# Channel attention with the values folded into the attention matrix, and blank products in the second step

## The diff under test

Since y = att (Wv x + bv), the transposed y is the transpose of x (with a row of ones) times B = Wv' att', where Wv' is the value weights with their bias. Once, in step 0, TensorE transposes the value weights into `wvt_s`. In each step, ScalarE copies x in the order in which y wants its positions (`xp_sb`) in the place where it evicted the values. After the token scores (in step 0 between the two halves of the next image's queries) TensorE forms B in four products of 192 columns, ScalarE evicts it to `b_sb`, and four products give y. The second half of the token attention's values (`values(1)`) comes ahead of y. In the second step 24 and 16 blank products (128 columns, zeros) are put around the turned tokens. The next image's load waits for `y_mm` in place of `v_mm`.

```diff
...
@@ -44,7 +44,7 @@
 H_EXP, W_EXP = 10, 14
 EXPONENT = 0x7F800000
 FC_EXP = 5
-WARM_A = 32
+WARM_A, WARM_H, WARM_T = 32, 24, 16
 WARM_L1 = (36, 14, 4, 14)
 TINY = 1e-15
 ROOT_EXP = 64
@@ -176,7 +176,8 @@
         xtm = sb("xtm", [P, 2, T, C])
         early = sb("early", [P, T * 2 * C + T * HW])
         qk_sb = early[:, 0:T * 2 * C].rearrange("p (t c) -> p t c", t=T)
-        v_sb = sb("v_sb", [CH, 2, 2 * P])
+        xp_sb = sb("xp_sb", [CB, 2, 2 * P])
+        wvt_s, b_sb = wq_s, wv_s
         att_sb = sb("att_sb", [CH, 2, C])
         att_nm = sb("att_nm", [CH, 2])
         att_sum = sb("att_sum", [CH, 2])
@@ -270,7 +271,7 @@
         o_dst = sb("o_dst", [P, RING], I32)
 
         ps = [ctx.enter_context(nc.psum_tensor(f"ps{i}", [P, 512], F32)) for i in range(8)]
-        B_QK, B_HT, B_V, B_U, B_LOG, B_SC, B_ATT = (ps[0], ps[1]), ps[2], ps[3], ps[4], ps[5], ps[6], ps[7]
+        B_QK, B_HT, B_B, B_U, B_LOG, B_SC, B_ATT = (ps[0], ps[1]), ps[2], ps[3], ps[4], ps[5], ps[6], ps[7]
         B_H2T, B_Z, B_Y, B_PT, B_WO, B_OUT, B_RT = ps[0], ps[1], ps[2], ps[3], ps[5], ps[6], ps[7]
         B_FC, B_PR, B_XT = ((ps[0], ps[1]), (ps[2], ps[3])), (ps[4], ps[5]), ps[7]
         B_H2T_LAST, B_RT_NEXT, B_RT_LAST = ps[6], ps[5][:, 384:], ps[6][:, 384:]
@@ -397,7 +398,7 @@
             def next_x(im):
 
                 nxt = Image(im.n + 1, 1 - im.p, None)
-                sp.wait_ge(S["v_mm"], im.n)
+                sp.wait_ge(S["y_mm"], im.n)
                 sp.wait_ge(S["t1_ok"], im.n)
                 load_x(nxt)
 
@@ -625,6 +626,8 @@
                 copy(mt_s[:, :, :], bank(B_MT, CB, 2, C + 1), L1_SCALE).then_inc(S["prep_ev"], 1)
                 act.wait_ge(S["prep_mm"], 2)
                 copy(nv_s[:, :, :], bank(B_NV, CB, 2, C)).then_inc(S["prep_ev"], 1)
+                act.wait_ge(S["wvt_mm"], 1)
+                copy(wvt_s[:, :, :], bank(B_B, CH, 2, C + 1)).then_inc(S["wvt_ev"], 1)
 
             def squares(im, layer, a, b):
 
@@ -639,6 +642,11 @@
 
                 act.wait_ge(S["qk_mm"], 2 * l0.n + 1)
                 copy(qk_sb[:, 0, :], B_QK[0][:, 0:2 * C], L0_SCALE).then_inc(S["qk_ev_a"], 1)
+
+            def values_mixed(l0):
+
+                act.wait_ge(S["b_mm"], l0.n + 1)
+                copy(b_sb[:, :, :], bank(B_B, CB, 2, C)).then_inc(S["b_ev"], 1)
 
             def measure(l0):
 
@@ -686,11 +694,12 @@
                     copy(hT_sb[:, :, :], bank(B_HT, CB, 2, HW)).then_inc(S["hT_ev"], 1)
                     larger_fc(l1)
                 if l0 is not None:
-                    act.wait_ge(S["v_mm"], l0.n + 1)
-                    for d in range(2):
-                        last = copy(v_sb[:, d, :].rearrange("d (r b a) -> d r b a", r=2, b=2),
-                                    bank(B_V, CH, 2, HW)[:, d, :].rearrange("d (a b r) -> d r b a", b=2, r=2))
-                    last.then_inc(S["v_ev"], 1)
+                    act.wait_ge(X_CM_IN[l0.p], 16 * (l0.k + 1))
+                    act.wait_ge(S["y_mm"], l0.n)
+                    for k, rows in enumerate((CH, CB)):
+                        last = copy(xp_sb[0:rows, k, :].rearrange("k (r b a) -> k r b a", r=2, b=2),
+                                    xcm[0:rows, l0.p, k, :].rearrange("k (a b r) -> k r b a", b=2, r=2))
+                    last.then_inc(S["xp_ok"], 1)
                 if l1 is not None and steady:
                     larger_rest(l1)
                 if second:
@@ -708,6 +717,8 @@
                 if l1 is not None:
                     act.wait_ge(S["u_mm"], l1.n + 1)
                     copy(u_sb[:, :, :], bank(B_U, CB, 2, HW)).then_inc(S["u_ev"], 1)
+                if l0 is not None and not steady:
+                    values_mixed(l0)
                 if second:
                     act.wait_ge(S["sc_ok"], l1.n + 1)
                     larger_fc(l1)
@@ -1273,10 +1285,19 @@
 
                 return two(bank(B_Z, P, T, C)[:, t, :], hT_sb[:, :, t * P:(t + 1) * P], nv_s)
 
-            def queries(l0):
+            def values_mixed(l0):
+
+                pe.wait_ge(S["wvt_ev"], 1)
+                pe.wait_ge(S["attT_ev"], l0.n + 1)
+                for c in range(2):
+                    for d in range(2):
+                        last = mm(bank(B_B, CB, 2, C)[:, c, :], wvt_s[:, d, c * CH:c * CH + CB], attT_sb[:, d, :], start=d == 0, stop=d == 1)
+                last.then_inc(S["b_mm"], 1)
+
+            def queries(l0, some=range(T)):
 
                 pe.wait_ge(X_CM_IN[l0.p], 16 * (l0.k + 1))
-                for t in range(T):
+                for t in some:
                     two(B_QK[t][:, 0:2 * C], xcm[:, l0.p, :, t * P:(t + 1) * P], wqk_s).then_inc(S["qk_mm"], 1)
 
             def tokens_turned(l1):
@@ -1320,11 +1341,12 @@
                     tokens_turned(l1)
                 if prepare is not None:
                     pe.wait_ge(S["w_v_in"], 32)
+                    pe.wait_ge(S["ident_ok"], 1)
+                    for d in range(2):
+                        for c, rows in enumerate((CH, CB)):
+                            last = tr(bank(B_B, CH, 2, C + 1)[:, d, c * CH:c * CH + rows], wv_s[0:rows, c, d * CH:(d + 1) * CH], ident[0:rows, 0:rows])
+                    last.then_inc(S["wvt_mm"], 1)
                 if l0 is not None:
-                    for d in range(2):
-                        last = two(bank(B_V, CH, 2, HW)[:, d, :], wv_s[:, :, d * CH:(d + 1) * CH], xcm[:, l0.p, :, :])
-                    last.then_inc(S["v_mm"], 1)
-
                     pe.wait_ge(S["qk_ev_a"], l0.n + 1)
                     pe.wait_ge(S["qk_ev_d"], l0.n + 1)
                     if second:
@@ -1334,10 +1356,12 @@
                             last = mm(bank(B_LOG, CH, 2, C)[:, c, :], qk_sb[:, t, c * CH:(c + 1) * CH], qk_sb[:, t, C:2 * C], start=t == 0, stop=t == T - 1)
                     last.then_inc(S["log_mm"], 1)
                 if second:
+                    warm_up(WARM_H)
                     tokens_turned(l1)
                     pe.wait_ge(S["wr_steps"], 1)
                     mm(B_SUM[:, SUM_AT + 4:SUM_AT + 5], ones_f[:, :], wr_maxp[:, :], start=True, stop=True).then_inc(S["wr_mm"], 1)
                     sums(l1)
+                    warm_up(WARM_T)
                 if prepare is not None:
                     prepare()
                 if l1 is not None and l0 is None:
@@ -1358,7 +1382,9 @@
                             last = tr(bank(B_ATT, CH, 2, C)[:, d, c * CH:(c + 1) * CH], att_sb[:, c, d * CH:(d + 1) * CH], ident[0:CH, 0:CH])
                     last.then_inc(S["att_mm"], 1)
                 if prepare is not None:
-                    queries(image(0, 1))
+                    queries(image(0, 1), (0,))
+                    values_mixed(l0)
+                    queries(image(0, 1), (1,))
                 if l1 is not None:
                     if l0 is None:
                         warm_up(WARM_L1[2], B_WO)
@@ -1368,24 +1394,24 @@
                     for t in range(T):
                         last = two(bank(B_SC, P, T, HW)[:, t, :], u_sb[:, :, t * P:(t + 1) * P], hT_sb)
                     last.then_inc(S["sc_mm"], 1)
+                if l0 is not None and prepare is None:
+                    values_mixed(l0)
                 if rt is not None:
                     norm_rows_turned(rt, B_H2T)
+                if l1 is not None:
+                    values(1).then_inc(S["z_mm"], 1)
                 if l0 is not None:
 
-                    pe.wait_ge(S["v_ev"], l0.n + 1)
-                    pe.wait_ge(S["attT_ev"], l0.n + 1)
+                    pe.wait_ge(S["xp_ok"], l0.n + 1)
+                    pe.wait_ge(S["b_ev"], l0.n + 1)
                     for r in range(2):
-                        for d in range(2):
-                            last = mm(bank(B_Y, P, 2, C)[:, r, :], v_sb[:, d, r * P:(r + 1) * P], attT_sb[:, d, :], start=d == 0, stop=d == 1)
+                        for k, rows in enumerate((CH, CB)):
+                            last = mm(bank(B_Y, P, 2, C)[:, r, :], xp_sb[0:rows, k, r * P:(r + 1) * P], b_sb[0:rows, k, :], start=k == 0, stop=k == 1)
                     last.then_inc(S["y_mm"], 1)
-                if l1 is not None and l0 is None:
-                    values(1).then_inc(S["z_mm"], 1)
                 b_rt = B_RT_NEXT if l0 is None else B_RT
                 if rt is not None:
                     routes(rt, b_rt)
                 if l1 is not None:
-                    if l0 is not None:
-                        values(1).then_inc(S["z_mm"], 1)
                     pe.wait_ge(S["p_exp"], l1.n + 1)
                     for t in range(T):
                         for s in range(T):
```

More of the change, by code:

```diff
@@ L73 @@
 spare_in dummy_in pad_in wsq_ok wsum_mm wsum_ev mg_ok pw_ok sc_ok whi_ok wlo_ok xbias_ok base_ok
-qk_mm v_mm log_mm att_mm y_mm wo_mm ht_mm u_mm z_mm sc_mm pt_mm out_mm h2t_mm rl_mm rank_mm prep_mm
-qk_ev_a qk_ev_d v_ev att_exp att_max att_rs att_norm attT_ev y_ev_a y_ev_d t1_ok st1_ok mv1_ok rstd1_ok h_ok
```

(2 more changed lines are left out.)

## The program it belongs to

```python
# x: (8, 192, 256), one matrix of channels by positions for each image
q = einsum('dc,nci->ndi', Wq, xf) + bq
k = einsum('dc,nci->ndi', Wk, xf) + bk
v = einsum('dc,nci->ndi', Wv, xf) + bv
logits = einsum('nci,ndi->ncd', q * scale, k * scale)
att = softmax(logits, axis=2)
y = einsum('ncd,ndi->nci', att, v)
y = swapaxes(y, 1, 2).reshape(n, c, h, w)
out = einsum('dc,nchw->ndhw', Wo, y) + bo
x = x + out
t = tokens(x)
t = t + attention(layernorm(t))
t = t + experts(layernorm(t))        # top 2 of 8, gelu
```

## The kernel as it stood

| | |
|---|---|
| median of 3 runs | 321.51 us (320.7 to 322.51) |
| the profiled execution: its time / its span | 321.45 us / 319.6 us |
| mean granted TensorE clock | 0.971 |
| PE busy | 289.2 us (90%) |
| DVE busy | 238.4 us (75%) |
| ACT busy | 215.0 us (67%) |
| POOL busy | 140.6 us (44%) |

### Its profile

The page is one execution under the profiler, slowest core; times in us unless marked ns, Lnnn a source line. Parts: engine busy times, 40 slices in busy tenths (PEclk is TensorE's granted clock), DMA queues, the critical chain, the costliest instruction groups (busy, mean ns, idle before and its releaser), DMA issues.

```text
span 319.6 us, 9860 instructions
## 1 busy us (share of the span) xinstructions
PE 289.2 (90%) x2949; PEld 257.7 (81%) x2950; DVE 238.4 (75%) x793; ACT 215.0 (67%) x473; POOL 140.6 (44%) x152
## 2 busy tenths in 40 slices
PE   8987999999999999999878876999999999999920
PEld 6766978787787978788668876999999999999920
DVE  3245688888879797898978997587887887878730
ACT  2357569686768769686488654677787787777710
POOL 5000030172634546271757563433645654645451
PEclk9997899999999999999999999899999999999995
DMA  6994172709173553501232453333443434344231
GB/s 176 338 293 135 16 280 61 236 29 282 49 242 93 163 182 92 205 34 40 64 88 67 87 121 70 52 54 49 62 62 53 71 51 66 56 56 55 27 38 12
DMA packets 25132, 33.63 MB, mean 105 GB/s; under 512 B 3088, under 2 KB 22324, under 8 KB 24084
## 3 DMA queue, kind: packets, MB, share of 16 engines
q1 hardware_dynamic: 17956, 26.33, 27.6%
q0 software_dynamic: 7152, 7.02, 14.9%
HBM read 23.16 MB, written 10.17 MB: 104 GB/s over the span
## 4 chain that ended last, share of the span: by engine, by line
PE 57%; DVE 17%; DMA 6%; issue 6%; ACT 4%; POOL 3%; SPq 3%; POOLq 1%; DVEq 1%; ACTq 0%
PE ps L1441 16%; PE ps L1451 14%; PE ps L1224 7%; PE ps L1225 6%; DMA raw<-w_ffn 4%; PE ps L1379 3%; DMA out<-o_sb,o_dst 2%; DVE st L803 2%; PE ps L1310 2%; POOL h_sb L562 2%; PE ps L1402 2%; DVE raw L1176 1%; PE ps L1403 1%; PE ps L1416 1%; PE ps L1358 1%
## 5 line engine op out<-in xcount | busy, mean ns | idle before, releaser
L593 POOL DMA_INDIRECT out<-o_sb,o_dst x39 | 69.6, 1786 | 65.2 <-DMA out<-o_sb,o_dst 35.8
L1441 PE MATMUL ps<-xt_sb,raw 128*128 128x128 f16 x1170 | 72.5, 220 | 6.0 <-DVE raw L940 6.0
L1441 PEld LDWEIGHTS ps<-xt_sb,raw 128*128 128x128 f16 x1170 | 67.4, 98 | 6.9 <-ACT xt_sb L612 3.9
L1451 PE MATMUL ps<-w_hi,raw 128*128 x468 | 62.7, 248 | 2.2 <-DVE raw L1176 2.2
L768 ACT ACTIVATE raw<-ps,inv_fc 128x512 f32<-128x512 f32 x78 | 41.1, 577 | 34.3 <-PE ps L1441 34.3
L1176 DVE SCALAR_TENSOR_TENSOR raw<-raw,g_sc 128x512 f16<-128x512 f32 x78 | 44.7, 613 | 23.3 <-ACT raw L773 23.3
L1451 PE MATMUL ps<-w_lo,raw 128*128 x234 | 58.0, 248 | 0.0
L773 ACT ACTIVATE raw<-raw,g_sc 128x512 f16<-128x512 f32 x78 | 43.5, 611 | 0.0
L1451 PEld LDWEIGHTS ps<-w_hi,raw 128*128 128x128 f16 x468 | 39.2, 99 | 4.4 <-issue 2.5
L542 POOL DMA_INDIRECT xrows<-pay,dst x32 | 34.1, 1065 | 12.7 <-issue 12.7
L636 ACT ACTIVATE w_hi<-raw,w_sc 128x768 f32 (+3 forms) x32 | 31.9, 1008 | 4.9 <-DVE w_sc L854 4.9
(11 more groups left out here) (220 smaller groups left out, 575.1 us busy)
## 6 DMA issues: line engine op xcount, KB each, us to landing
raw<-w_ffn SPq DMA_DIRECT2D x8, 1344.0 KB, 7.1
early<-xrows SPq DMA_DIRECT2D x39, 97.0 KB, 1.9
raw<-w_ffn SPq DMA_DIRECT2D x8, 384.0 KB, 4.9
xcm<-x_cm SPq DMA_DIRECT2D x8, 192.0 KB, 4.3
xtm<-x_tm SPq DMA_DIRECT2D x8, 192.0 KB, 4.3
out<-t SPq DMA_DIRECT2D x8, 192.0 KB, 2.0
xrows<-padb SPq DMA_DIRECT2D x15, 97.0 KB, 10.1
bpr_s<-b_pr SPq DMA_DIRECT2D x1, 768.0 KB, 7.0
```

What stands on the lines that cost most here:

```text
L593: g.indirect_dma_start(out, bass.IndirectOffsetOnAxis(o_dst[:, t.u:t.u + 1], 0), o_sb[:, t.u, :], None, compute_op=ALU.add).then_inc(SCAT_ ...
L1441: last = mm(bank(B_FC[fc.g][h], P, b - a, P)[:, f - a, :], w[:, fc.g, at + f * P:at + (f + 1) * P], xt_sb[:, fc.g, x, :], start=i == 0, st ...
L1451: last = mm(B_PR[pr.g][:, 0:C], gs[:, pr.g, f, :], w[:, bass.ds(e_pr, 1), at + f * C:at + (f + 1) * C].rearrange("p e c -> p (e c)"), star ...
```

## Expected

The prediction took an alternation of VectorE and TensorE to bound the kernel where the change acts. It summed 321.5 + 10.5 (six steady steps) - 0.5 (second step) = 331.5 us, range 324 to 337.

## Timing with the edit

Run time went up by 3.7%.

The changed kernel took 333.47 us (median; 331.63 to 335.24) against 321.52 us for the kernel before: slower, ratio 1.037, 95% interval 1.0297 to 1.0442. Its profiled execution took 335.24 us, with a span of 333.4 us and a mean granted clock of 0.962.

A forecast was written before the change was run, and what follows sets the result against it.

The forecast's parts named there:

- The value products set no end in the stretch before the transposes: First stretch of a steady step, 10.85 us: taking four value products out ends no wait, only lengthens TensorE's 0.32 us idle.
- The four products that form B (value weights times attention) cost their full length in the stretch after the transposes: Second stretch of a steady step, 7.18 us, where TensorE never rests: four added products of 192 columns cost 1.35 us.
- The whole cost of a steady step is 1.75 us: Each steady step: 1.35 + 0.75 - 0.36 (VectorE's wait given back) = 1.75 us, 10.5 us over six steps.
- The token values: Second stretch of a steady step: second half of the other values moves ahead of y, about 0.75 us in all.
- the strongest rival: Blanks give back the whole 3.4 us and VectorE absorbs the added products in its tail: about 319 us; faster 0.11.
- ScalarE's new eviction hides: ScalarE's added eviction in a step: hidden behind the transposes and values, no time of its own counted.
- The second step changes by about -0.5 us: Second step, 12.10 us at clock 0.72: up to 3.4 us shorter, 1.35 us added, weight rounding held back; about -0.5 us.
- The blanks could give back up to 3.4 us of slow clock: Second step: at full clock instead of 0.72, it would be up to 3.4 us shorter.
- upward risk: TensorE's longer pauses could lower its clock and push the time up; no size given; slower overall 0.83.

## Afterwards

### Why the prediction was right, and where its sizes were off

The main cause of the slowdown: four products were taken out of a stretch whose end VectorE sets and put into one in which TensorE has no rest. In a steady step the stretch from the attention transposes to the residual sum grew from 7.18 to 8.61 us, the other one stayed at 10.85 us, and six such steps make 8.6 us. About 3.3 us more come from one ScalarE instruction put too early in the second step. These two come near the 11.95 us measured (321.52 to 333.47), but they don't close the account: step 0 and the clock in the second step, both below, differ too.

- *The value products set no end in the stretch before the transposes.* Right. That stretch is 10.85 us before and after the change, and with half of the value products left out of the steady steps the kernel took 318.79 us against 318.99 us. TensorE's wait for the normalised attention grew from 0.48 to 1.18 us in both instead.
- *The four products that form B (value weights times attention) cost their full length in the stretch after the transposes.* Right: 1.35 us forecast, 1.30 us in the trace after. Four such products with an unused result, added to the kernel before, lengthened that stretch by 1.31 us and the kernel by 7.0 us (interval 5.1 to 9.8).
- *The whole cost of a steady step is 1.75 us.* Too large: it was 1.43 us. The end of y moved by 1.96 us against the transposes (from 3.99 to 5.95 us), where the products of B and the token values ahead of y had been put at 2.10. The token values were put at 0.75 us; their two parts make 0.85 us (0.52 and 0.33) in the trace before and 0.71 us after. VectorE gave back 0.53 us, not 0.36: its copies of y and its routing ran without a pause into the residual sum, and took 0.19 us less themselves. It did not absorb the added products, as the strongest rival (about 319 us) had it. So this term was 10.5 us in the sum and 8.6 us on the chip.
- *ScalarE's new eviction hides.* True in the steady steps, where B was evicted at 96.07 to 96.56 us and y began at 96.92 us, behind the token values.
- *The second step changes by about -0.5 us.* This step failed. The prediction has 3.4 us of slow clock to win and 1.35 us of products to pay, which leaves -2.05 us, and gives no size for the weight roundings that ScalarE holds back behind the new eviction. Nor does it say what follows: ScalarE stood idle for 3.45 us, VectorE 3.85 us behind it, TensorE 2.06 us at the end of that chain, and then the clock was at 0.50. Against the trace of the kernel before, the second step grew by 2.3 to 2.4 us in two traces of the changed kernel, and the third by 0.3 and 1.7 us beyond the 1.43 us of a steady step: +2.6 and +4.1 us in place of -0.5. With only this eviction moved behind the roundings, the kernel took 329.73 us against 332.98 us on the same chip (the latter without one run of 337.35 us): 3.3 us. In the two traces of that comparison the second step fell from 20.44 to 16.59 us, of which 1.0 us lies ahead of the eviction, where the clock had already fallen in the first.
- *The blanks could give back up to 3.4 us of slow clock.* No run bears this out. Without them the changed kernel stands at a ratio of 1.038 (1.028 to 1.048) to the kernel before, with them at 1.037, which is too coarse to price them. At a clock of 1.00 the second step took 13.96 us in its old form and 16.59 us in the new one with the late eviction: 2.6 us more, in which the 40 blanks (1.50 and 1.05 us of TensorE) and the products of B are not told apart.
- *Step 0 has no term in the sum.* In two traces the first queries begin at 4.84 us and take the same time; the first residual sum comes at 20.88 us with step 0 as before and at 21.38 us in the changed kernel: 0.5 us more. What causes it stays open.

The two misses had opposite signs (-1.9 us in the steady steps, +3.1 and +4.6 us in the second and third by these traces), so it is luck that the forecast of 331.5 us lies nearer to the 333.47 us than its terms do to theirs. The fall of the clock behind a pause, which the prediction named as an upward risk, did happen, in the second step: at its logits, behind pauses of 0.99 and 0.81 us, and at its end, behind 2.06 us. From the fourth step to the last steady one the clock stayed at 1.00.

### What to carry to other kernels

Cut a repeated step at its hand-overs and ask which engine is busy without a pause in each part: taking work out of a part that another engine sets gains nothing, and work put into a full part costs its whole length, even if the total falls. When an eviction is added to an engine's list, look at what stands behind it in that list and how long its input takes; a product that comes late should not be waited for ahead of work that is ready. A pause in a chain of engines can cost more than its own length, since TensorE may come back from it at half clock.

### What the hardware showed

The second step of unchanged code took 18.13 us in the trace of the kernel before, at a mean granted clock of 0.81, and 13.96 us at 1.00 in the trace of the run that added products to the steady steps only: 4.2 us from one execution to another, more than the 3.4 us that the blanks were weighed for. The first pair of queries, right behind the blanks at the start, took 1.62, 1.48 and 1.20 us in three traces and 0.88 us in the other five; the profile gives a granted clock of 1.00 for the longest of them too, so the cause is not shown. The Trainium skill's page "TensorE: Matmul & The Clock Gate", in its Part 1, says that the clock has the two levels of 1.2 and 2.4 GHz and that the number of slow products at a start varies from run to run. Windows at 0.50 and at 1.00 agree with the first, and the times of the first queries with the second.

In the changed kernel the clock was at 1.00 from 33 to 37 us, TensorE paused for 2.06 us, and from 39 to 42 us it was at 0.50. The repeated pauses of 0.76 to 1.18 us and of 0.53 to 0.74 us in each step from 62.29 us on left it at 1.00. And the same pauses need not end alike: behind 0.99 and 0.81 us the logits of the second step had a clock of 0.50 and 0.53 in two traces of the changed kernel (2.85 and 2.72 us) and ran in 1.51 us, at 1.00, in three traces with the same code up to there.
